# Front of the second expert stage group by group, one turn for all combine weights, and attention's sums turned singly

### Which function is being tuned?

```python
x = x + attention(layernorm(x))        # 16 heads of 8, exp(scores * decay) @ v, divided by its sum
x = x + ffn_160_experts(layernorm(x))  # top 8 by sigmoid
x = x + memory(layernorm(x))           # scan of chunks of 64 tokens, a 128x128 state for each sequence
x = x + experts8(layernorm(x))         # the stage behind the changed front

def experts8(x):                       # x: 2048 tokens x 128
    scores = softmax(x @ gate_w.T)                     # 8 experts, 4 groups of 2
    top_groups = top_k(max_in_group(scores), 2)
    w, ids = top_k(where(in(top_groups), scores, 0), 2)
    combine = scatter(ids, w / w.sum(-1))              # tokens x 8
    gate, up = split(einsum("th,eih->tei", x, w13))    # 256 each
    return einsum("tei,ehi->th", silu(gate) * up * combine[:, :, None], w2)
```

### Which lines change?

At the front of the last stage, the memory's output is added to x group by group inside the norm; group 3 is normalised by VectorE and no longer by ScalarE; the low halves `xl` of groups 0 and 1 are made by VectorE, those of 2 and 3 by GpSimd; two fillers in place of four stand before each later group's transposes. ScalarE's tables are loaded by small early activations. The first passes come in the order: half 0 for groups 0 and 1, half 1 for groups 0 and 1, half 0 for groups 2 and 3. The row of each group of expert 0 is taken and signalled singly. `combine2` is stored expert by expert, so that one 128 x 128 turn at step 3 gives all rows of weights, in place of 16 turns ahead of step 2. In attention, the four turns of a pair's sums come one each behind rounds 1 to 4, in place of two each behind rounds 2 and 4.

```diff
@@ buffers
-        combine2 = sb("combine2", [P, NT, NE2])
-        c2T = fold[0:NE2, :, :].rearrange("p a b -> p (a b)")
+        combine2_rows = sb("combine2", [P, NE2, NT])
+        combine2 = combine2_rows[:].rearrange("p e t -> p t e")
+        c2T = fold[:, 0, 0:P]
@@ sp
-            sp.wait_ge(c2T_ready, 2)
-            sp.dma_start(c2_dram, c2T).then_inc(c_saved, 16)
+            sp.wait_ge(c2T_ready, 1)
+            sp.dma_start(c2_dram.rearrange("e (t p) -> (e t) p", p=P), c2T).then_inc(c_saved, 16)
@@ gpsimd
-            for g in range(G):
+            pool.wait_ge(xl_ready, G + 2)
+            for g in range(2, G):
                 pool.wait_ge(xh_ready, G + g + 1)
                 pool.tensor_tensor(xl[:, cols], xnT[:, cols], xh[:, cols].bitcast(F32), ALU.subtract).then_inc(xl_ready, 1)
@@ scalar
-            norm(3, high_x)
+            act.activation(early_table[:], half[:, 0:1], ACT.Exp)
+            take_xnT3(0)
+            act.wait_ge(rstd_ready, 3 * G + 2)
+            for t in range(TPG, 2 * TPG):
+                ins = act.activation(xn[:, t, :], x[:, t, :], ACT.Identity, bias=shift[:, t:t + 1], scale=rstd[:, t:t + 1])
+            ins.then_inc(odd_ready, 1)
+            high_x(0)
+            for g in range(1, G):
+                take_xnT3(g)
+                high_x(g)
             act.wait_ge(shifted, 1)
             act.activation(exp8, soft[:], ACT.Exp).then_inc(exp2_ready, 1)
-            high_x(G - 1)
+            act.activation(early_table[:], half[:, 0:1], ACT.Silu)
...
+            first_gate(0, 0)
+            first_gate(1, 1)
             for c in range(2):
-                ready(act, gate_z, G + c)
+                ready(act, gate_z, 2 + c)
                 act.activation(act_out[c], bank(4 + 2 * c), ACT.Silu).then_inc(silu2_ready, 1)
+            first_gate(4, 2)
+            first_gate(5, 3)
...
+            take_row(0)
+            take_row(1)
             act.sem_inc(hh2_ready, CREDIT)
-            take_c2T(0)
+            high_part(1, 1, hid[0], hid2_ready, down2_done, hh2_ready)
+            take_row(2)
+            take_row(3)
@@ tensor, attention
-                        if p in (2, 4):
-                            turn(j * 6 + b, b % 2, p // 2 - 1)
+                        if 1 <= p <= 4:
+                            turn(j * 6 + b, b % 2, p - 1)
@@ tensor, front
-            norm(3, router_logits2, 4)
+            norm(3, router_logits2, 2)
...
+            for g in range(2):
+                first_z(g, 0, 2 * g)
+            pe.wait_ge(parts_loaded[CB - 1], loaded2 + 16)
             pe.wait_ge(shifted, 1)
+            for g in range(2):
+                first_z(g, 1, 4 + 2 * g)
+            for g in range(2, G):
+                pe.wait_ge(first_taken, g - 1)
+                first_z(g, 0, 2 * (g - 2))
-            pe.wait_ge(first_taken, G)
-            spare(0, 2)
             pe.wait_ge(combine2_ready, 1)
             for g in range(G):
+                pe.wait_ge(first_taken, 3 + g // 2)
                 for t in range(TPG):
-                    ins = pe.matmul(bank(g)[:, t * P:(t + 1) * P], across(combine2[:, g * TPG + t, 0:1], P), ident[:],
+                    ins = pe.matmul(bank(g)[:, t * P:(t + 1) * P], across(combine2_rows[:, 0, g * TPG + t:g * TPG + t + 1], P), ident[:],
                                     start=True, stop=True)
-            for h in range(2):
-                pe.wait_ge(cb_loaded[h], row_loads(h) + 16)
-                for t in range(NT // 2):
-                    ins = pe.transpose(wide[h][0:NE2, t * P:(t + 1) * P], combine2[:, h * (NT // 2) + t, :], ident[:])
-                ins.then_inc(c2T_psum, 1)
@@ tensor, ffn_step
+                if first and c == 3:
+                    pe.wait_ge(cb_loaded[1], row_loads(1) + 16)
+                    pe.transpose(bank(3)[:, 0:P], combine2_rows[:].rearrange("p e t -> p (e t)"), ident[:]).then_inc(c2T_psum, 1)
@@ vector
-            for g in range(G):
+            def add_memory(g):
                 dve.wait_ge(mem_psum, g + 1)
                 dve.tensor_tensor(x[:, ts, :], x[:, ts, :], bank(g).rearrange("p (t d) -> p t d", t=TPG), ALU.add)\
                     .then_inc(x_ready, 1)
-            norm(3)
+            norm(3, add_memory)
+            low_x(3, 0)
+            low_x(3, 1)
...
+            first_gated(0)
+            first_gated(1)
...
                 dve.tensor_tensor(hid[c % 2], gated[c % 8], cb[u][:, g * GW:(g + 1) * GW], ALU.mult).then_inc(hid2_ready, 1)
+                if isinstance(i, int) and n == 0:
+                    first_gated(2)
+                    first_gated(3)
```

More of the change, by code:

```diff
@@ L332, in build @@
         w_up_ready = sem("w_up_ready")
+        row_taken, ROWS_FROM = w_up_ready, 3
         folds_ready = sem("folds_ready")
@@ L732, in norm @@
                     pool.wait_ge(var_ready, G * k + g + 1)
-                    if k and g % 2:
+                    shifted_x = k and g % 2 and (k, g) != (3, G - 1)
+                    if shifted_x:
                         link.sign(pool.tensor_scalar(shift[:, ts], mv[:, ts, 0], -1.0, None, ALU.mult))
@@ L1178, in _, with take_xnT3, first_gate, take_row @@
                     act.activation(kept[b], state[b][:], ACT.Copy, scale=steps[:, n + 1, b, 0:1]).then_inc(side_ready, 1)
-            norm(3, high_x)
+            act.activation(early_table[:], half[:, 0:1], ACT.Exp)
+            def take_xnT3(g):
+                n = 3 * G + g
+                act.wait_ge(xnT_psum, n + 1)
+                act.activation(xnT[:, g * GW:(g + 1) * GW], bank(n % 2), ACT.Copy).then_inc(xnT_ready, 1)
+            take_xnT3(0)
[7 more added lines that the diff above has]
+                high_x(g)
             act.wait_ge(shifted, 1)
             act.activation(exp8, soft[:], ACT.Exp).then_inc(exp2_ready, 1)
-            high_x(G - 1)
+            act.activation(early_table[:], half[:, 0:1], ACT.Silu)
             act.sem_inc(silu2_ready, CREDIT)
-            for g in range(G):
-                ready(act, gate_z, g)
+            def first_gate(nth, g):
+                ready(act, gate_z, nth)
                 act.activation(gated[g], bank(2 * (g % 2)), ACT.Silu).then_inc(silu2_ready, 1)
-                ready(act, up_z, g)
+                ready(act, up_z, nth)
                 act.activation(first_up[g], bank(2 * (g % 2) + 1), ACT.Copy).then_inc(first_taken, 1)
+            first_gate(0, 0)
+            first_gate(1, 1)
             for c in range(2):
-                ready(act, gate_z, G + c)
+                ready(act, gate_z, 2 + c)
                 act.activation(act_out[c], bank(4 + 2 * c), ACT.Silu).then_inc(silu2_ready, 1)
-            for g in range(G):
+            first_gate(4, 2)
+            first_gate(5, 3)
+            def take_row(g):
                 act.wait_ge(c2T_psum, g + 1)
@@ L1198, in _ @@
                     ins.then_inc(cb_loaded[g // 2], 16)
+                else:
+                    ins.then_inc(row_taken, 1)
+            take_row(0)
+            take_row(1)
             act.sem_inc(hh2_ready, CREDIT)
-            def take_c2T(h):
-                act.wait_ge(c2T_psum, G + h + 1)
-                act.activation(c2T[:, h * S:(h + 1) * S], wide[h][0:NE2, :], ACT.Copy).then_inc(c2T_ready, 1)
-            take_c2T(0)
+            high_part(1, 1, hid[0], hid2_ready, down2_done, hh2_ready)
+            take_row(2)
+            take_row(3)
             def ffn_step(i, c, last):
@@ L1211, in ffn_step @@
                 if isinstance(i, int) and n < 2:
-                    if n == 1:
-                        high_part(n, c, hid[0], hid2_ready, down2_done, hh2_ready)
-                        take_c2T(1)
                     return
@@ L1219, in ffn_step @@
                     act.activation(act_out[c % 2], bank(4 + 2 * (c % 2)), ACT.Silu).then_inc(silu2_ready, 1)
+                if isinstance(i, int) and n == 3:
+                    act.wait_ge(c2T_psum, G + 1)
+                    act.activation(c2T, bank(3)[:, 0:P], ACT.Copy).then_inc(c2T_ready, 1)
                 high_part(n, c, hid[(c - 1) % 2], hid2_ready, down2_done, hh2_ready)
@@ L1247, in norm @@
                         pe.wait_ge(xn_ready, g + 1)
-                    elif g % 2:
+                    elif g % 2 and (k, g) != (3, G - 1):
                         pe.wait_ge(odd_ready, G // 2 * (k - 1) + g // 2 + 1)
                     else:
-                        pe.wait_ge(xn_ready, G + G // 2 * (k - 1) + g // 2 + 1)
+                        pe.wait_ge(xn_ready, G + G // 2 * (k - 1) + (g + 1) // 2 + 1)
                     for t in range(TPG):
@@ L1443, in products, with turn @@
                         ins.then_inc(pv_done, 1)
-                def turn(i, s, half_):
-                    if half_ == 0:
+                def turn(i, s, t):
+                    if t == 0:
                         ready(pe, evac_ready, i)
-                    for t in range(2 * half_, 2 * half_ + 2):
```

(45 more changed lines are left out.)

### Where does the old version spend its time?

The page is one execution under the profiler, slowest core; times in us unless marked ns, Lnnn a source line. Parts: engine busy times, 40 slices in busy tenths (PEclk is TensorE's granted clock), DMA queues, the critical chain, the costliest instruction groups (busy, mean ns, idle before and its releaser), DMA issues.

```text
span 1017.8 us, 19514 instructions
## 1 busy us (share of the span) xinstructions
PE 947.4 (93%) x5246; PEld 641.9 (63%) x5246; DVE 765.0 (75%) x1700; ACT 791.9 (78%) x1368; POOL 235.8 (23%) x375
## 2 busy tenths in 40 slices
PE   5498888889889999999999999999998998999997
PEld 2221222222255888888888888888885997888885
DVE  6533333333368899999999999999997887699997
ACT  6599999999968777887787787778785775755554
POOL 3767975554670000000000000000005113100000
PEclk9799999999999999999999999999999999999999
DMA  5659979787722877777767776777631000043421
GB/s 137 183 174 281 284 251 265 233 259 246 250 85 73 305 234 239 251 231 242 253 226 243 252 234 236 253 232 243 244 107 62 1 1 2 19 134 109 129 88 42
DMA packets 96457, 186.50 MB, mean 183 GB/s; under 512 B 10636, under 2 KB 55308, under 8 KB 96396
## 3 DMA queue, kind: packets, MB, share of 16 engines
q1 hardware_dynamic: 96212, 185.33, 56.9%
q10 hardware_dynamic: 192, 0.52, 0.2%
HBM read 149.84 MB, written 35.98 MB: 183 GB/s over the span
## 4 chain that ended last, share of the span: by engine, by line
PE 74%; ACT 15%; DVE 5%; issue 2%; POOL 2%; DMA 1%; ACTq 0%; SPq 0%; DVEq 0%; POOLq 0%
PE bank L1553 30%; PE bank L1566 17%; ACT ring L1033 11%; PE bank L1560 8%; PE bank L1419 8%; PE bank L1441 4%; PE bank L1450 1%; DVE stats L1806 1%; PE bank L1680 1%; PE bank L1690 1%; DMA k_stack<-k_parts 1%; DVE state L2160 1%; POOL rstd L736 1%; DVE bank L1955 1%; POOL m_norm L907 0%
## 5 line engine op out<-in xcount | busy, mean ns | idle before, releaser
L1553 PE MATMUL bank<-xh,w_parts 128*128 128x512 f32 x896 | 276.7, 390 | 1.3 <-ACT xn L1190 1.3
L1123 ACT ACTIVATE bank<-bank 128x512 f32<-128x512 f32 x320 | 186.3, 582 | 90.1 <-PE bank L1553 90.0
L1033 ACT ACTIVATE ring<-bank 128x1024 f32<-128x1024 f32 x256 | 239.5, 1021 | 12.2 <-DVE bank L1955 11.7
L2064 DVE TENSOR_TENSOR bank<-bank,ring 128x512 f32<-128x512 f32 x320 | 223.9, 700 | 26.2 <-ACT bank L1123 3.9
L1566 PE MATMUL bank<-hh,w_parts 128*128 128x512 f32 x768 | 237.1, 390 | 0.0
L2053 DVE TENSOR_TENSOR hl<-bank,hh 128x512 fp32r<-128x512 f32 x320 | 217.9, 681 | 0.1
L1553 PEld LDWEIGHTS bank<-xh,w_parts 128*128 128x128 f32 x896 | 167.2, 188 | 38.5 <-POOL xl L914 1.7
L1117 ACT ACTIVATE hh<-bank 128x512 fp32r<-128x512 f32 x320 | 190.1, 594 | 0.5 <-DVE bank L2064 0.5
L1955 DVE TENSOR_TENSOR bank<-bank,corner 128x128 f32<-128x128 f32 x256 | 63.9, 295 | 167.2 <-PE bank L1419 167.0
L1553 PE MATMUL bank<-xl,w_parts 128*128 128x512 f32 x448 | 174.4, 389 | 0.0
L1566 PEld LDWEIGHTS bank<-hh,w_parts 128*128 128x128 f32 x768 | 144.0, 188 | 30.7 <-ACT hh L1117 1.0
(11 more groups left out here) (320 smaller groups left out, 1023.6 us busy)
## 6 DMA issues: line engine op xcount, KB each, us to landing
ring<-c_rows SPq DMA_DIRECT2D x172, 512.0 KB, 4.8
w_parts<-w_pairs SPq DMA_DIRECT2D x160, 128.0 KB, 2.9
w_pairs<-xh SPq DMA_DIRECT2D x16, 768.0 KB, 5.4
w_pairs<-xl SPq DMA_DIRECT2D x16, 512.0 KB, 3.9
big<-in_w_exp SPq DMA_DIRECT2D x16, 384.0 KB, 5.9
q_stack<-q_parts SPq DMA_DIRECT2D x32, 192.0 KB
w_ffn_parts<-xl SPq DMA_DIRECT2D x16, 384.0 KB, 4.9
w_parts<-w_ffn_parts SPq DMA_DIRECT2D x16, 384.0 KB, 3.1
```

What stands on the lines that cost most here:

```text
L1033: act.activation(ring[:, c % RING * S:(c % RING + 1) * S], wide[(m + c) % SB][:], ACT.Exp, bias=-BOUND).then_inc(exp_done, 1)
L1123: act.activation(bank(4 + c % ZB), bank(4 + c % ZB), ACT.Silu).then_inc(silu_ready, 1)
L1553: ins = pe.matmul(out_, w[i], x_[j], start=start and k == 0, stop=stop and k == 2, skip_group_check=not start)
L2064: dve.tensor_tensor(bank(4 + c % ZB), bank(4 + c % ZB), cb[u][:, g * GW:(g + 1) * GW], ALU.mult).then_inc(hid_ready, 1)
```

### How fast was the old version?

| what | value |
| --- | --- |
| time, median of 3 (lowest to highest) | 1020.47 us (1020.0 to 1024.17) |
| profiled execution: its own time, span | 1019.52 us, 1017.8 us |
| granted TensorE clock, mean; 851.8 to 915 us | 0.989; 1.00 |
| TensorE busy | 947.4 us (93%) |
| VectorE, ScalarE, GpSimd busy | 765.0, 791.9, 235.8 us |
| TensorE busy from 878.3 to 900 us | 21.70 of 21.70 us |
| fillers L1245 on the chain, twice | 1.04 us from 862.99, 1.03 us from 865.27 |
| VectorE from `soft` to `combine2` done (L2190 to L2225) | 868.91 to 877.12 us |
| longest wait of TensorE at the front, for ScalarE L1190 / GpSimd `xl` | 1.3 us, until 872.61 |
| starts of score groups L1419 from 202.75 us, distance | 1.84, 1.90, 1.84, 1.91, 1.83, 1.92, 1.84 us |

### Faster or slower?

The edit hardly moved the run time (-0.35%).

| | before | changed |
| --- | --- | --- |
| time, median of 20 runs (lowest to highest) | 1020.51 us (1019.24 to 1024.30) | 1017.32 us (1014.19 to 1021.96) |
| ratio, 95% interval | 1 | 0.9965 (0.9955 to 0.9975) |
| profiled execution: its own time, span | 1019.52, 1017.8 us | 1016.25, 1014.5 us |
| granted TensorE clock, mean of the profiled span | 0.989 | 0.986 |

By the ratio the change made the kernel 3.6 us faster (3.2 us by the medians); 6.2 us were forecast. So 1017.32 us lies only 0.2 us inside the stated range, and a gain of over 0.5%, which was given the largest chance, did not come (it is 0.35%). The runs of the changed kernel lie far apart, and each lists its granted clock: the fastest, 1014.19 us, had 0.991, the three slowest, from 1020.98 us, had 0.981.

The account below looks back on a forecast made before the run. One path at the front of the second expert stage (memory sums, norm, logits, choice of experts, then TensorE) sets the pace. 1020.5 less 5.0 (front) and 1.2 (attention) gives 1014.3 us, range 1012.3 to 1017.5.

Parts of the forecast that it names:

- Logits 2.0 us sooner: Front of the last stage: one 0.62 us add for four (2.48 us) and fewer fillers end the logits some 2.0 us earlier.
- The spread rows of weights 1.5 us closer behind the logits, set by the choice of experts: Front: rows began 10.25 us behind the logits; passes now need 8.2 us, weights about 8.7 and set the start; gain 1.5.
- One turn for sixteen, 1.5 us: Front, expert weights: 16 turns taking 1.78 us become one of about 0.25 us; gain 1.5 us.
- Front 5.0 us in all: Front of the second expert stage: earlier logits, closer rows and the single turn together gain 5.0 us, all reaching the end.
- The way to a slower kernel: Front: fewer fillers and a wait for weights halve the clock some 14 us, ending near 1021.5 us; slower by over 0.5%: 0.03.
- Attention 1.2 us, at most 2: Attention: a single turn (0.22 us) fits TensorE's 0.24 us idle, a pair (0.44) doesn't; 32 pairs, bound about 2 us, taken 1.2.

### Why the time came out 3.6 us lower and not 6.2

The main cause: at the front of the last stage TensorE's granted clock falls from 1.00 to 0.50 (from 2.4 to 1.2 GHz) for about 13.7 us in more than half of the executions of the changed kernel, and takes back the front's gain. With the changed front alone, attention left as it was, the ratio to the kernel before is 1.0005 (0.9989 to 1.0021): nothing. With attention's single turns alone it is 0.9965 (0.9954 to 0.9977), the measured gain of the whole change.

How often the clock falls is read from the mean clock of each run. Of all profiles, the four with 13.7 us at half have 0.981 to 0.983 and the others 0.985 to 0.989. By that sign (0.984 or less) 18 of the changed kernel's 32 runs fell, 9 of 11 with the changed front alone, and 1 of 31 of the kernel before.

That the time still lies inside the stated range is in part luck: the front, forecast at 5.0 us, gave nothing over the runs, and attention, forecast at 1.2 us, gave 3.6.

- **Logits 2.0 us sooner.** Right in kind: 1.7 us in the execution whose clock held.
- **The spread rows of weights 1.5 us closer behind the logits, set by the choice of experts.** Right: the rows began 3.3 us sooner in all, where 3.5 were forecast. TensorE waited 0.4 us for the weights, whose last two products over the strided weights take 0.39 us each and not 0.29.
- **One turn for sixteen, 1.5 us.** Right (step 2, TensorE's work right behind the rows and that turn, began 4.8 us sooner), but 0.9 us was lost at once: TensorE waited 0.7 us for VectorE, whose first product with a row stood behind a credit that ScalarE gave only after the copy of row 1. With that credit moved ahead of the rows the wait was gone, and the first down product came 0.8 us closer behind the start of step 2. The forecast let TensorE run without idle time behind the rows and had missed this wait in the code.
- **Front 5.0 us in all.** The term that was mis-sized most. With the clock held it gave 3.9 us (29.85 against 33.72 us from the turn of the memory's output to the first down product). With the clock fallen it cost 1.6 to 1.8 us (35.31 and 35.48 us).
- **The way to a slower kernel: half clock at the front for some 14 us, about 7 us given back, near 1021.5 us, taken as the unlikely case.** That is what happens in more than half of the executions, for 13.7 us, at a cost of 5.6 us; the one profiled took 1021.27 us. The mechanism was named rightly and the chance of it was far too low. The kernel before with two fillers for four and nothing else showed it by itself: eight of 12 runs at 1023.63 to 1025.51 us with clocks of 0.981 to 0.983. The sum counted only the time of the fillers, 0.5 us for each of two groups, and not what they held up. The changed kernel's two fastest runs, 1014.19 and 1014.59 us, are where the forecast of 1014.3 lay.
- **Attention 1.2 us, at most 2.** Right in mechanism: rounds with a turn take 1.84 us and no longer 1.90, and the exponentials 1.6 us less in the profile with the single turns alone. Too small for the time: that kernel was 3.6 us faster. In its profile another 1.3 us came from a clock that held behind attention and had fallen there before; about 0.9 us of the 3.6 is in no profile. Whether single turns hold the clock there is open: it held in four of six profiles with single turns and in none of three with turns in pairs, but the changed kernel fell there in both of its own (0.75 from 295 to 300 us and 0.57 from 300 to 305 us in the first).

What stays open is the exact condition of the fall at the front. Filling TensorE's 1.75 us wait for ScalarE with six more fillers gave the changed kernel a ratio of 0.9928 to before, where it had 0.9974 (two chips, each beside its own runs of the kernel before), but the profile still shows 6.8 us of half clock behind 6 us in which TensorE was busy for 5.83. With four fillers for two in each later group and 1.29 us of wait left the ratio was 0.9973, no better than with two, though the one profile shows 6.8 us of half clock and not 13.7. Waits at the front therefore matter, but are not all of it.

On this the Trainium skill, "TensorE: Matmul & The Clock Gate", Part 1, says that the throttled clock is the default and activity releases it, and that the monitor runs free of the kernel's start, so that one kernel's transitions vary from run to run. With the first half five falls agree, which came 1.2 to 1.9 us behind the end of a wait of 1.29 to 1.76 us; a sixth does not fit it plainly, as its wait was 0.37 us and it came 5.7 us later, with TensorE almost fully busy. The second half agrees with two executions of the changed kernel of like activity, one with 1.00 and one with 0.52 from 862 to 876 us.

### What carries over to other kernels?

Filler products of TensorE are not free time to be collected: before cutting them, ask what the stretch behind costs at half clock, here 5.6 us against about 1 us of fillers, and try them first where the longest wait is. One profile can miss this; look at the mean clock of every run beside its time. A credit given "at the opening" belongs ahead of the work that its receiver doesn't depend on, and a single small instruction fits a gap (0.24 us) that a pair of them (0.44 us) overruns, here 32 times.

### What did the runs show of the hardware?

- The clock fell to half during or after a stretch of nearly full work: TensorE busy for 5.83 of 6.00 us at a mean of 0.99, then 0.50 for 6.8 us (changed kernel with eight fillers in the wait for ScalarE).
- Once fallen at the front it stayed at half for 13.7 us in four profiles, with TensorE busy for all of it (14.00 of 14.00 us at 0.52), and for 6.8 us in two others; no other length was seen there.
- Executions of one kernel sort by it: mean clock over the span 0.991 at 1014.19 us and 0.981 at 1021.96 us, the same program.
